# A ViT block on one core: image units before seam rows, GpSimd's mode work in smaller pieces, two states and the biases moved up

## The chip, the cores and the metric

The kernel runs on one core of a Trainium2 chip. Its time is the device time of one execution in microseconds; of several timed runs the median is given. The core has five engines with a queue each: TensorE (PE: matmuls; PEld is its weight load), VectorE (DVE), ScalarE (ACT), GpSimd (POOL) and SyncE (SP), which here only issues DMAs. The engines work side by side and wait for each other through semaphores.

## The reference, cut to what matters

```
gray  = x . (0.2989, 0.587, 0.114)              # x: 16 images, 3 x 256 x 256
edge  = (|conv(gray, sx)| + |conv(gray, sy)|)/2 # h: 16 x 256 x 256
xn    = layernorm(layernorm(h)) * gamma + beta
K     = Re(C . exp(Lambda * pos))               # 64 modes, 256 taps for 256 channels
h     = h + causal_conv(xn, K) + D * xn         # along the 256 rows
h     = h + FFN(layernorm(h))                   # ternary weights, int8-like activations
```

The convolution is exact and long: each of the 256 channels has its own filter of 256 taps.

## The kernel before

**Edge stage.** The rows of an image lie on the 128 partitions, two halves (s = 0, 1) to an image; a *unit* is one half of two images, and there are NU = 16 units. Every engine walks its own loop over k = 0 to 15, written out by hand, and in it the pieces for the filter are put at chosen k:

- SP issues the load of each unit's three colours (`load_unit`, L398) into one of UG = 4 buffers. From unit 4 on it first waits until the gray image of the unit four before it is done. In its queue lie, after units 0 to 3, nine small loads (`load_small`, L414 to L419: C for the modes, gamma, beta, D), then unit 4, four loads of seam rows (`load_seam`, L407), unit 5, four more of these, and units 6 to 15. Seam rows are the rows on both sides of the border between the two halves; the edge values of the two border rows are computed apart, on POOL (`seam_gray`) and DVE (`seam_taps`, `seam_sum`), stored to DRAM at u = 10 (L464) and patched into `h` by ACT's DMAs (`patch`, L885).
- ACT takes the red channel (`red`, L895), rounds the gray image to fp16 (`high_gray`, L903) and takes magnitudes (L915, L916). DVE adds green and blue (`to_gray`, L1497, L1502) and sums the two magnitudes into `h` (`edge_sum`, L1510; from unit 12 L1513 straight from PSUM). POOL makes the remainder of the rounding (`low_gray`, L668). PE does 18 matmuls to a unit (`edges`, L1129), into two pairs of PSUM banks; `edges(u)` waits for `low_gray(u)` and for `edge_sum(u-2)`, which frees its banks.
- Between these stand the pieces for the filter: on POOL `magnitudes` at k = 1, `seam_gray` at 2, `factors` (all 16 small operations) at 3, `turned` and `basis_terms` at 4, `channel_products` at 6, `mode_far` at 7; on DVE `mode_powers` at 2, the seam at 4, `mode_matrices` at 5, `mode_basis` at 6, `filter_taps` at 8, `state_weights` at 10, `filter_largest` at 11, `filter_parts` at 14 (it releases the store of the filter, L468); on PE the transposes at 3, 9, 10, 12 and `filter_products` at 7.
- From k = 7 on, DVE takes statistics of `h` (L1534), POOL makes scale and shift of a group of tokens, ACT normalizes (`token`, L930, L934: z32 and its fp16 part `zhi`) and POOL takes the remainder `zlo` (L674). The last group's scales are made on DVE (`token_scales`, up to L1555), and so are its last two tokens (L1566, L1570 zhi, L1572 zlo).

**Convolution stage.** There are NG = 16 groups of 16 channels. SP loads a group's Toeplitz blocks from DRAM (`load_toeplitz`, L442, two DMAs of 512 and 256 KB) into one of six slots, in order, with a transposing DMA of the ternary weights after groups 9 and 13 (`weight_transposed`, L476; each waits for ACT's signs, L995). PE does `near(g)` (48 matmuls to a group, L1221), then `natural(g-1)` (L1231 adds the far half through the state sum `ust`, L1235 turns back what ACT evicted, L983), and at eight places `state(i)` (six matmuls for 32 channels, L1203 to L1205). DVE multiplies the states by their weights (`state_products`, L1584), POOL adds the pair (`state_sum`, L743) and then the bias onto `h` (`add_bias`, two operations, L749). DVE adds a finished group to `h` (`add_tiles`, L1635) once `natural(g)` and the bias of its pair of groups are done; `natural(g)` waits for the add of group g-2, which frees its bank. `state(0)` runs right after the edge stage, `near(0)` when all `zlo` are done, `weight_total(0)` (L1152) and `state(1)` after `near(0)`. From g = 9 DVE also takes statistics over the first 160 channels (`head_stats`, L1646). Then comes the feed-forward part, which the change doesn't touch.

Of the kernel before, what the change touches and what calls it, by code (L numbers as in the profile page):

```python
# [8 lines left out]
def build_vit_block(nc, x, scharr, gamma, beta, lam_re, lam_im, c_re, c_im, d_skip, w_gate, w_up, w_down, out):  # L9
# [78 lines left out]
    with ctx:  # L88
# [242 lines left out]
        s_up = sem("s_up")  # L331
        s_silu = sem("s_silu")
        s_prod = sem("s_prod")
        s_am = sem("s_am")
# [11 lines left out]

        NSMALL = 9
        TAIL = NU
# [32 lines left out]
        def natural_bank(g):  # L381

            return bank[4 if g == NG - 1 else 6 + g % 2]

        def state_slot(i):

            return (early_p if i < 3 else state_p)[:, i % 2]

        @block.sync
        def _(sp):  # L390
# [17 lines left out]

            def load_small():

                for a, src in enumerate((c_re, c_im)):
                    for k in range(KC):
                        rows = src[k * P:(k + 1) * P, :].rearrange("p (a n) -> p a n", a=1).broadcast_to((P, 2, N))
                        sp.dma_start(cc[:, k, 2 * a:2 * a + 2, :], rows).then_inc(s_small, 16)  # L414
# [94 lines left out]
        def _(pool):  # L509
# [53 lines left out]

            def factors():

# [7 lines left out]
                tt(t2, decay, xi, ALU.mult)  # L573
                tt(gi, t1, t2, ALU.add)
                pool.wait_ge(s_inv2, 1)
                tt(gr, gr, inv, ALU.mult)
# [174 lines left out]
            for i in range(UB):  # L751
                state_sum(i)
                add_bias(i)

# [359 lines left out]
        def _(pe):  # L1114
# [18 lines left out]
            def modes_transposed():  # L1133
                pe.wait_ge(s_small, 16 * NSMALL)
                pe.wait_ge(s_sel, 5)
# [40 lines left out]
            for k in range(TAIL):  # L1176
                edges(k)
                if k == 3:
                    modes_transposed()
                if k == 7:  # L1180
                    filter_products()
                if k == 9:
                    powers_transposed()
                if k == 10:
                    largest_tap()
                if k == 12:
                    largest_spread()

            def state(i):

                if i == 0:
                    pe.wait_ge(s_sw, 1)
                    pe.wait_ge(s_h, NU - 1)
                    pe.wait_ge(s_zlo, NU // 2)
                ch = slice(UC * i, UC * i + UC)
                for k in range(2):
                    m = 2 * i + k
                    if m == 2:
                        pe.wait_ge(s_h, NU)
                    elif m >= 3:  # L1200
                        pe.wait_ge(s_sprod, m - 2)
                    hi, lo = (state_w[:, e, N * k:N * k + 2 * N] for e in range(2))
                    T.matmul(bank[m % 3], hi, zhi[:, 0:B, ch], start=True, stop=False)  # L1203
                    T.matmul(bank[m % 3], hi, zlo[:, 0:B, ch], start=False, stop=False)
                    T.matmul(bank[m % 3], lo, zhi[:, 0:B, ch], start=False, stop=True).then_inc(s_state, 1)  # L1205

            def near(g):
# [17 lines left out]
            def natural(g):  # L1225

                if g >= 2:
                    pe.wait_ge(s_cadd, g - 1)
                pe.wait_ge(s_ust, g // 2 + 1)
                dst = natural_bank(g).rearrange("p (c t) -> p c t", t=NT)  # L1230
                T.matmul(dst[:, :, B:], far_basis[:, :], ust[:, g // 2 % 3, CG * (g % 2):CG * (g % 2) + CG, :],  # L1231
# [112 lines left out]
        def _(dve):  # L1344
# [230 lines left out]
            def state_products(i):  # L1575
# [5 lines left out]
                for k in range(2):  # L1581
                    dve.wait_ge(s_state, 2 * i + k + 1)
                    weight = state_c[:, k, UC * i:UC * i + UC].rearrange("p (c b) -> p c b", b=1).broadcast_to((P, UC, B))
                    V.tensor_tensor(state_slot(i)[:, k].rearrange("p (c b) -> p c b", b=B), bank[(2 * i + k) % 3].rearrange("p (b c) -> p c b", b=B),  # L1584
                                    weight, op=ALU.mult).then_inc(s_sprod, 1)
# [9 lines left out]
            for k in range(TAIL):  # L1595
# [6 lines left out]
                if k == 2:  # L1602
                    mode_powers()
                if k == 4:
                    seam_taps()
                    seam_sum()
                if k == 5:
                    mode_matrices()
                if k == 6:
                    mode_basis()  # L1610
                if k == 8:
                    filter_taps()
                if k == 10:
                    state_weights()
                if k == 11:
                    filter_largest()
# [219 lines left out]
```

## Time and profile before

| | us |
|---|---|
| median of 3 runs | 270.11 (269.3 to 270.93) |
| the profiled execution | 272.77, its span 271.0 |
| edge stage: PE's first matmul to the end of `edges(15)` | 10.2 to 82.6 |
| gap up to `near(0)` | 82.6 to 93.9 |
| convolution: `near(0)` to the end of `natural(15)` | 93.9 to 155.2 |
| feed-forward part | 155.2 to 271.0 |

Each row below is a line of the profiled execution. In the timeline a line is "start, length, engine, line, operation, out<-in, xcount [idle time before it <- who ended it]", all times from the start of the span; merged instructions of one kind stand in one line. PE lengths contain the pipeline's latency, so that the step from one matmul's start to the next is the pace.

### The profile page before, as it was taken

What the parts mean: (1) busy time and instruction counts of PE and PEld (TensorE: products, weight loads), DVE (VectorE), ACT (ScalarE), POOL (GpSimd) and SP (SyncE); (2) the same over time, 40 slices, a digit from 0 to 9 for tenths busy, and PEclk for the clock granted to TensorE, in tenths of its full rate; (3) what the DMA queues carried; (4) which work ended last, traced back from release to release, by engine and by line L of the source; (5) the groups of instructions that cost most, each with busy time, mean ns of one, the idle gap of its engine ahead of it and who ended that gap; (6) DMA issues with size and microseconds to landing.
All of it is one profiled execution on the core that took longest, in us unless ns stands there. A gap on an engine that the chain in (4) does not pass through costs nothing. (4 is left out here: it accounts for less than half of the span.)

```text
span 271.0 us, 5476 instructions
## 1 busy us (share of the span) xinstructions
PE 227.2 (84%) x1862; PEld 135.5 (50%) x1862; DVE 225.6 (83%) x381; ACT 181.1 (67%) x308; POOL 198.9 (73%) x302
## 2 busy tenths in 40 slices
PE   0496987999994199999999758588979999999975
PEld 0142433544441166888777523255545666565654
DVE  3874895997899976756689999999996899999993
ACT  6443743469979846698962339949773996877733
POOL 8544779767989899997668256867897555977582
PEclk9999999999999559999999988999997999999999
DMA  6889966554459999999999400343449555558575
GB/s 194 268 216 249 343 202 194 176 185 146 148 203 186 218 217 218 216 195 220 217 186 205 35 2 0 48 83 74 101 86 157 120 130 138 116 119 173 123 155 168
DMA packets 78122, 43.55 MB, mean 161 GB/s; under 512 B 42509, under 2 KB 77709, under 8 KB 78095
## 3 DMA queue, kind: packets, MB, share of 16 engines
q1 hardware_dynamic: 78088, 43.22, 70.5%
q8 instruction: 12, 0.20, 0.3%
q14 instruction: 12, 0.10, 0.1%
q10 hardware_dynamic: 10, 0.03, 0.0%
HBM read 29.31 MB, written 4.49 MB: 125 GB/s over the span
## 5 line engine op out<-in xcount | busy, mean ns | idle before, releaser
L1129 PE MATMUL psum<-mixed,bparts 128*128 128x512 f16 x288 | 65.7, 387 | 14.8 <-POOL mixed L668 12.5
L1129 PEld LDWEIGHTS psum<-mixed,bparts 128*128 128x128 f16 x288 | 27.9, 98 | 50.7 <-POOL mixed L668 13.5
L815 POOL TENSOR_SCALAR toe<-toe,ptm 128x1024 f16<-128x1024 f32 x31 | 34.8, 1123 | 9.9 <-DVE ptm L1764 4.1
L1748 DVE TENSOR_TENSOR toe<-psum,raw 128x1024 f32<-128x1024 f32 x30 | 36.7, 1223 | 5.0 <-PE psum L1285 2.7
L1060 ACT ACTIVATE raw<-psum,gsc 128x1024 f32<-128x1024 f32 x32 | 35.8, 1118 | 2.6 <-PE psum L1285 1.4
L1285 PE MATMUL psum<-wgT,mixed 128*128 128x512 bf16 x128 | 34.5, 393 | 3.0 <-ACT raw L1060 3.0
L1752 DVE TENSOR_REDUCE ptm<-toe 128x1 f32<-128x1024 f32 x30 | 36.4, 1215 | 0.6
L1285 PE MATMUL psum<-wuT,mixed 128*128 128x512 bf16 x128 | 34.6, 395 | 0.0
L1221 PE MATMUL psum<-toe,zhi 128*32 128x128 f16 x448 | 26.6, 324 | 8.7 <-DVE zlo L1572 8.7
L1308 PE MATMUL psum<-wdT,toe 128*128 128x256 f16 x256 | 33.1, 273 | 0.0
L749 POOL TENSOR_TENSOR h<-h,bias 128x512 f32<-128x512 f32 x16 | 30.5, 1966 | 0.0
L1221 PEld LDWEIGHTS psum<-toe,zhi 128*32 128x32 f16 x448 | 23.7, 233 | 12.5 <-POOL zlo L674 9.2
L1308 PEld LDWEIGHTS psum<-wdT,toe 128*128 128x128 f16 x256 | 25.1, 98 | 5.0 <-issue 0.3
L1635 DVE SCALAR_TENSOR_TENSOR h<-psum,ksc,h 128x512 f32<-128x512 f32 (+2 forms) x17 | 16.4, 970 | 12.9 <-PE psum L1235 12.2
L1069 ACT ACTIVATE mixed<-psum,ysc 128x256 f32<-128x256 f32 x28 | 13.4, 478 | 19.9 <-PE psum L1308 15.1
L668 POOL TENSOR_TENSOR mixed<-gray_b,mixed 128x512 f16<-128x512 f32 x16 | 18.5, 1157 | 11.0 <-ACT mixed L903 10.8
L1221 PE MATMUL psum<-toe,zlo 128*32 128x128 f16 x224 | 22.1, 321 | 0.0
L983 ACT ACTIVATE mixed<-psum 128x512 f32<-128x512 f32 x16 | 9.7, 607 | 18.4 <-PE psum L1221 18.3
L1285 PEld LDWEIGHTS psum<-wuT,mixed 128*128 128x128 bf16 x128 | 12.9, 101 | 16.4 <-issue 2.2
L903 ACT ACTIVATE mixed<-gray_b 128x512 f16<-128x512 f32 x16 | 10.1, 631 | 14.6 <-DVE gray_b L1502 14.5
L1221 PEld LDWEIGHTS psum<-toe,zlo 128*32 128x32 f16 x224 | 19.1, 250 | 0.0
L831 POOL TENSOR_TENSOR h<-h,mixed 128x512 f32<-128x512 f32 x14 | 17.9, 1279 | 1.0
(216 smaller groups left out, 504.3 us busy)
## 6 DMA issues: line engine op xcount, KB each, us to landing
img<-in_x_dram SPq DMA_DIRECT2D x16, 768.0 KB, 6.7
toe<-filters SPq DMA_DIRECT2D x14, 512.0 KB, 9.5
out_dram<-h SPq DMA_DIRECT2D x32, 128.0 KB, 2.1
toe<-filters SPq DMA_DIRECT2D x14, 256.0 KB, 10.0
raw<-in_L_ffn_w_gate_dram SPq DMA_DIRECT2D x1, 1024.0 KB, 7.2
img<-in_L_ffn_w_up_dram SPq DMA_DIRECT2D x1, 1024.0 KB, 5.7
img<-in_L_ffn_w_down_dram SPq DMA_DIRECT2D x1, 1024.0 KB, 8.0
gray_b<-filters SPq DMA_DIRECT2D x2, 512.0 KB, 10.0
```

The costliest lines, as they stand in the source:

```text
L668: pool.tensor_tensor(gparts[:, u % PS, 1, :, 1:H + 1], gray[:, u % GS], gparts[:, u % PS, 0, :, 1:H + 1], op=ALU.subtract).then_inc(s_glo, 1)
L749: pool.tensor_tensor(h[:, t, ch], h[:, t, ch], bias[:, s:s + 1, ch].broadcast_to((P, B, UC)), op=ALU.add).then_inc(s_hb, 1)
L815: pool.tensor_scalar(pq[:, n % QR, :], prod[:, n % PR, :], ptm[:, 2, n % TR:n % TR + 1], HMAGIC, op0=ALU.mult, op1=ALU.add).then_inc(s_pq, 1)
L831: pool.tensor_tensor(h[:, n:n + 2, :], h[:, n:n + 2, :], ysb[:, n % YR:n % YR + 2, :], op=ALU.add).then_inc(s_out, 2)
L1060: nc.scalar.activation(gate[:, c % 2].rearrange("p (j n) -> p j n", j=2), psum[:, 0:2, :], ACT.Silu, scale=gsc[:, 0, bass.ds(n, 1)]).then_ ...
L1129: last = T.matmul(dst, bparts[:, bp, 3 * o + dx, :], gparts[:, u % PS, gp, :, dx:dx + H], start=(dx + i == 0), stop=(dx + i == 4))
L1221: last = T.matmul(psum[32 * j:32 * j + NT, 4 + g % 2, P * q:P * q + P], z[:, 0:NT, g * CG + c], blocks[:, c // CR, :, c % CR, e], start=(k ...
L1285: last = T.matmul(bank[b0 + j], xT[:, c % 2, k, :], w[:, k, IC // 2 * j:IC // 2 * (j + 1)], start=(k == 0), stop=(k == KC - 1))
L1308: last = T.matmul(dst, pT[:, c % QR, o, :], wdT[:, o, :], start=False, stop=(o == IC - 1))
L1635: return V.scalar_tensor_tensor(out=dst, in0=natural_bank(g).rearrange("p (c t) -> p t c", t=NT)[:, tiles], scalar=ksc[:, 4:5], in1=dst, o ...
L1748: V.tensor_tensor(prod[:, n % PR].rearrange("p (j n) -> p j n", j=2), psum[:, 2 + 2 * (n % 2):4 + 2 * (n % 2), :], gate[:, n % 2].rearrang ...
L1752: V.tensor_reduce(ptm[:, 0, n % TR:n % TR + 1], prod[:, n % PR, :], axis=AX.X, op=ALU.max, apply_absolute_value=True).then_inc(s_am, 1)
```

## The change

In words: SP's queue after units 0 to 3 becomes four loads of C (`load_modes`, with its own semaphore), unit 4, unit 5, four seam loads, unit 6, four seam loads, unit 7, the five other small loads, and the rest; the seam store stands after unit 11 instead of 10. POOL's `factors` is cut in two (`first_factors`, eight operations, at k = 2, the rest at 4); `seam_gray` goes to 3, `turned` to 5, `basis_terms` to 6, `channel_products` to 7, `mode_far` to 9. DVE and PE follow: nearly every piece one k later, `mode_matrices` at 4 ahead of the seam at 5. In the convolution `state(0)` waits for the last scales on DVE and is followed by `state(1)`, whose second bank is 7, ahead of `near(0)`; `near(0)` starts when all `zhi` are there and waits for `zlo` before its ninth matmul; `weight_total(0)` goes behind `near(1)`, and from index 5 on the states move up (`STATE_AT`). POOL does bias before sum from i = 3.

```diff
-    STATE_AT = {0: 1, 1: 2, 2: 3, 4: 4, 6: 5, 8: 6, 10: 7}
+    STATE_AT = {1: 2, 2: 3, 4: 4, 5: 5, 7: 6, 9: 7}
...
+        def state_bank(m):
+            return bank[7 if m == 3 else m % 3]
...
-            load_small()
-            for u in range(UG, NU):
+            load_modes()
+            load_unit(UG)
+            for u in range(UG + 1, NU):
                 load_unit(u)
-                if u < UG + 2:
-                    load_seam(range(2 * (u - UG), 2 * (u - UG) + 2))
-                if u == 10:
+                if u < UG + 3:
+                    load_seam(range(2 * (u - UG - 1), 2 * (u - UG - 1) + 2))
+                if u == UG + 3:
+                    load_small()
+                if u == 11:
                     sp.wait_ge(s_seam, 1)
...
+                if k == 2:
+                    first_factors()
                 if k == 3:
-                    factors()
-                if k == 2:
                     seam_gray()
                 if k == 4:
+                    factors()
+                if k == 5:
                     turned()
+                if k == 6:
                     basis_terms()
-                if k == 6:
+                if k == 7:
                     channel_products()
-                if k == 7:
+                if k == 9:
                     mode_far()
...
             for i in range(UB):
-                state_sum(i)
-                add_bias(i)
+                if i < 3:
+                    state_sum(i)
+                    add_bias(i)
+                else:
+                    add_bias(i)
+                    state_sum(i)
...
-                if k == 7:
+                if k == 8:
                     filter_products()
-                if k == 9:
+                if k == 10:
                     powers_transposed()
...
                 if i == 0:
                     pe.wait_ge(s_sw, 1)
-                    pe.wait_ge(s_h, NU - 1)
+                    pe.wait_ge(s_h, NU)
                     pe.wait_ge(s_zlo, NU // 2)
+                    pe.wait_ge(s_nr, CHAIN)
...
-                    for k, (z, e) in enumerate(((zhi, 0), (zlo, 0), (zhi, 1))):
+                    for k, (z, e) in enumerate(((zhi, 0), (zhi, 1), (zlo, 0))):
+                        if g == 0 and q == 0 and k == 2:
+                            pe.wait_ge(s_zlo, len(ACT_TOKENS))
+                            pe.wait_ge(s_zlod, len(DVE_TOKENS))
...
             state(0)
-            pe.wait_ge(s_zlo, len(ACT_TOKENS))
-            pe.wait_ge(s_zlod, len(DVE_TOKENS))
+            state(1)
+            pe.wait_ge(s_zhi, len(ACT_TOKENS))
+            pe.wait_ge(s_zhd, len(DVE_TOKENS))
             for g in range(NG):
                 near(g)
-                if g == 0:
+                if g == 1:
                     weight_total(0)
...
             state_products(0)
+            state_products(1)
```

## Rows read from the trace of the kernel before

**Rows 1.** Busy time in three stretches: stretch, length, each engine's busy time, granted clock, DMA share, GB/s.
```profile
10.00:83.00 73.00, 67.76 (x306) 30.34 (x306) 59.52 (x120) 44.65 (x83) 54.05 (x99) 1.00 0.69 210
94.00:152.00 58.00, 57.00 (x906) 44.52 (x906) 43.09 (x49) 38.59 (x38) 49.23 (x26) 0.93 1.14 203
90.00:92.00 2.00, 0.00 (x0) 0.00 (x0) 1.93 (x4) 1.97 (x4) 1.53 (x2) 0.50 1.12 214
```

**Rows 2.** PE in the edge stage, from the timeline: the three long stalls.
```profile
25.96 4.07 PE L1129 MATMUL psum<-mixed,bparts 128*128 128x512 f16 x18 [2.09 <-DVE h L1510]
...
39.75 4.08 PE L1129 MATMUL psum<-mixed,bparts 128*128 128x512 f16 x18 [0.90 <-POOL mixed L668]
...
45.25 4.08 PE L1129 MATMUL psum<-mixed,bparts 128*128 128x512 f16 x18 [1.42 <-POOL mixed L668]
```

**Rows 3.** The timeline of SP and ACT ahead of the first stall.
```profile
9.73 1.28 SPq L414 DMA_DIRECT2D cc<-in_L_attn_CI_dram  x2
13.68 0.43 SPq L398 DMA_DIRECT2D img<-in_x_dram  x1
14.15 4.54 SPq L407 DMA_DIRECT2D toe<-in_x_dram  x4
18.73 0.59 SPq L398 DMA_DIRECT2D img<-in_x_dram  x1
23.16 0.60 ACT L895 ACTIVATE psum<-img 128x512 f32<-128x512 f32 x1 [3.87 <-DMA img<-in_x_dram]
```

**Rows 4.** DVE's seam work, first and last row, and POOL ahead of the last two stalls.
```profile
33.24 1.42 DVE L1375 TENSOR_TENSOR toe<-toe,taps 128x576 f32<-128x576 f32 x2
36.47 0.23 DVE L1383 TENSOR_TENSOR toe<-toe 128x64 f32<-128x64 f32 x1
38.56 1.13 POOL L668 TENSOR_TENSOR mixed<-gray_b,mixed 128x512 f16<-128x512 f32 x1
44.06 2.60 POOL L668 TENSOR_TENSOR mixed<-gray_b,mixed 128x512 f16<-128x512 f32 x2
```

**Rows 5.** The gap before the convolution, timeline of DVE and PE.
```profile
88.65 0.17 DVE L1555 TENSOR_TENSOR nr<-psum,nr 128x8 f32<-128x8 f32 x1
92.36 0.69 DVE L1570 CAST zhi<-psum 128x512 f16<-128x512 f32 x1
93.88 0.39 PE L1221 MATMUL psum<-toe,zhi 128*32 128x128 f16 x4 [8.72 <-DVE zlo L1572]
```

**Rows 6.** PE between `near(0)` and `near(2)`, at half clock, and one state later, timeline.
```profile
95.93 1.01 PE L1152 MATMUL psum<-wsum,ones 128*128 128x1 f32 x4 [0.18 <-ACT tern L944]
96.80 0.59 PE L1203 MATMUL psum<-zhi,state_w 128*128 128x512 f16 x1
98.89 0.63 PE L1205 MATMUL psum<-zhi,state_w 128*128 128x512 f16 x1
101.29 1.22 PE L1231 MATMUL psum<-mixed,far_basis 128*128 128x256 f32 x2
102.30 0.77 PE L1235 MATMUL psum<-ident,mixed 128*128 128x128 f32 x4
...
113.25 0.70 PE L1231 MATMUL psum<-mixed,far_basis 128*128 128x256 f32 x2
113.78 0.60 PE L1235 MATMUL psum<-ident,mixed 128*128 128x128 f32 x4
```

**Rows 7.** Waits from 94 to 160 (total, times, longest), then PE's last row of the convolution.
```profile
POOL mixed L743 <- DVE z L1584: 7.2, 3, 3.2
PE psum L1231 <- DVE h L1635: 1.7, 3, 0.7
154.56 0.60 PE L1235 MATMUL psum<-ident,mixed 128*128 128x128 f32 x4
```

**Rows 8.** The last Toeplitz load: its issue in the timeline, its way to landing (DMA view).
```profile
141.23 0.64 SPq L442 DMA_DIRECT2D toe<-filters  x1
toe<-filters SPq DMA_DIRECT2D x1, 256.0 KB, 7.4
```

More of the change, by code:

```diff
@@ L332, in build_vit_block @@
         s_silu = sem("s_silu")
+        s_cc = sem("s_cc")
         s_prod = sem("s_prod")
@@ L345, in build_vit_block @@
         s_zero = sem("s_zero")
-        NSMALL = 9
+        NMODES = 2 * KC
+        NSMALL = 5
         TAIL = NU
@@ L407, in load_seam, with load_modes @@
                         sp.dma_start(seam_x[p:p + B, :, :, at:at + hi - lo], x[:, :, P - 2 + r:P + 1 + r, lo:hi]).then_inc(s_seamx, 16)
-            def load_small():
+            def load_modes():
                 for a, src in enumerate((c_re, c_im)):
@@ L413, in load_small @@
                         rows = src[k * P:(k + 1) * P, :].rearrange("p (a n) -> p a n", a=1).broadcast_to((P, 2, N))
-                        sp.dma_start(cc[:, k, 2 * a:2 * a + 2, :], rows).then_inc(s_small, 16)
+                        sp.dma_start(cc[:, k, 2 * a:2 * a + 2, :], rows).then_inc(s_cc, 16)
+            def load_small():
                 sp.dma_start(gamma_b[:, :], gamma.rearrange("(a n) -> a n", a=1).broadcast_to((P, H))).then_inc(s_small, 16)
@@ L562, in magnitudes, with first_factors @@
                 pool.tensor_tensor(mag[:, 1, :], euler[:, 2:], mag[:, 0, :], op=ALU.pow).then_inc(s_mag, 1)
-            def factors():
+            def first_factors():
                 pool.wait_ge(s_base, 1)
@@ L574, in factors @@
                 tt(gi, t1, t2, ALU.add)
+            def factors():
                 pool.wait_ge(s_inv2, 1)
@@ L1133, in modes_transposed @@
             def modes_transposed():
-                pe.wait_ge(s_small, 16 * NSMALL)
+                pe.wait_ge(s_cc, 16 * NMODES)
                 pe.wait_ge(s_sel, 5)
@@ L1179, in _ @@
                     modes_transposed()
-                if k == 7:
+                if k == 8:
                     filter_products()
-                if k == 9:
+                if k == 10:
                     powers_transposed()
-                if k == 10:
+                if k == 11:
                     largest_tap()
-                if k == 12:
+                if k == 13:
                     largest_spread()
@@ L1197, in state @@
                     m = 2 * i + k
-                    if m == 2:
-                        pe.wait_ge(s_h, NU)
-                    elif m >= 3:
+                    if m == 3:
+                        pe.wait_ge(s_kpair, 1)
+                    elif m > 3:
                         pe.wait_ge(s_sprod, m - 2)
                     hi, lo = (state_w[:, e, N * k:N * k + 2 * N] for e in range(2))
-                    T.matmul(bank[m % 3], hi, zhi[:, 0:B, ch], start=True, stop=False)
-                    T.matmul(bank[m % 3], hi, zlo[:, 0:B, ch], start=False, stop=False)
-                    T.matmul(bank[m % 3], lo, zhi[:, 0:B, ch], start=False, stop=True).then_inc(s_state, 1)
+                    T.matmul(state_bank(m), hi, zhi[:, 0:B, ch], start=True, stop=False)
+                    T.matmul(state_bank(m), hi, zlo[:, 0:B, ch], start=False, stop=False)
+                    T.matmul(state_bank(m), lo, zhi[:, 0:B, ch], start=False, stop=True).then_inc(s_state, 1)
             def near(g):
@@ L1229, in natural @@
                 pe.wait_ge(s_ust, g // 2 + 1)
+                if g == 1:
+                    pe.wait_ge(s_sprod, 4)
                 dst = natural_bank(g).rearrange("p (c t) -> p c t", t=NT)
@@ L1239, in _ @@
             state(0)
-            pe.wait_ge(s_zlo, len(ACT_TOKENS))
-            pe.wait_ge(s_zlod, len(DVE_TOKENS))
+            state(1)
+            pe.wait_ge(s_zhi, len(ACT_TOKENS))
+            pe.wait_ge(s_zhd, len(DVE_TOKENS))
             for g in range(NG):
                 near(g)
-                if g == 0:
+                if g == 1:
                     weight_total(0)
@@ L1583, in state_products @@
                     weight = state_c[:, k, UC * i:UC * i + UC].rearrange("p (c b) -> p c b", b=1).broadcast_to((P, UC, B))
-                    V.tensor_tensor(state_slot(i)[:, k].rearrange("p (c b) -> p c b", b=B), bank[(2 * i + k) % 3].rearrange("p (b c) -> p c b", b=B),
+                    V.tensor_tensor(state_slot(i)[:, k].rearrange("p (c b) -> p c b", b=B), state_bank(2 * i + k).rearrange("p (b c) -> p c b", b=B),
                                     weight, op=ALU.mult).then_inc(s_sprod, 1)
@@ L1604, in _ @@
                 if k == 4:
+                    mode_matrices()
+                if k == 5:
                     seam_taps()
                     seam_sum()
-                if k == 5:
-                    mode_matrices()
-                if k == 6:
+                if k == 7:
                     mode_basis()
-                if k == 8:
+                if k == 9:
                     filter_taps()
-                if k == 10:
+                if k == 11:
                     state_weights()
-                if k == 11:
+                if k == 12:
                     filter_largest()
```

## The prediction

> **What bounds the kernel now.** I read the page's slices and then the busy times by stretch. In the edge stage [rows 1] TensorE is busy 67.8 of 73 us at full clock (1.00), the other engines less, VectorE most of them with 59.5. So TensorE sets the pace, and what can be won there is what it waits. The timeline of TensorE shows where: between its 18 matmuls of a unit, which take 4.07 us, it stops three times, 2.09, 0.90 and 1.42 us, 4.41 in all [rows 2]. In the convolution [rows 1] it is busy 57.0 of 58, and the DMA engines too are full: their share is 1.14. So two things run there side by side, TensorE's own instructions and the stream of Toeplitz loads, and the later one wins. The last load is issued at 141.23 and lands 7.4 later, at 148.6 [rows 8]; by the listing of the timeline `near(15)` starts about 1 us after that. Between the stages lies a gap in which only VectorE's chain counts: scales done at 88.65 + 0.17 = 88.8, last fp16 part at 92.36 + 0.69 = 93.05, `near(0)` at 93.88 [rows 5].
>
> **The first stall (2.09).** It ends with VectorE's edge sum [rows 2], which stood in VectorE's queue behind unit 4's gray image, and this behind ScalarE's red channel, which waited 3.87 us for the image and ran at 23.16 [rows 3]. Unit 4 was issued only at 13.68, after the small loads: C is through at 9.73 + 1.28 = 11.0 [rows 3], the other five take 2.6 us of the queue. Unit 5 came at 18.73, because four seam loads (4.54 us, 1.1 each) stood before it [rows 3]. Now unit 4 goes at about 11.0 and unit 5 at 11.7; it waits for the second gray image, which is there by then. If unit 4 needs the same 9.5 us to land (23.16 less 13.68) it is there at 20.5; with fewer bytes ahead of it I take 18 to 20. ScalarE wants it at about 19.3, TensorE wants the edge sum that hangs on it at 23.87. That leaves over 2 us: the stall goes whole. What SP is made to do later: eight seam loads after unit 5 and 6 and five small loads after unit 7, some 10.6 us of issue between unit 4 and unit 8, done by about 24; unit 8 is wanted near 34. The seam store is behind unit 11, whose gray wait is over before the seam sums are. Cost: nothing, and if the cover fails the patch of the border rows comes late to VectorE's statistics, which now have `mode_basis` ahead of them.
>
> **The second and third stall (0.90, 1.42).** GpSimd's `low_gray` came at 38.56, behind the whole of `factors`, and the next at 44.06 behind `turned` and `basis_terms` [rows 4]; each of them is a block of 4.4 to 5.3 us with a `low_gray` of 1.13, more than TensorE's 4.07. In the new order the blocks are about 3.2 (`first_factors`), 3.8 (`seam_gray`), 1.9, 2.3, 2.1, 1.6 us with a `low_gray` between any two. Only the seam's, 3.8 + 1.13, is longer than a unit, and `low_gray` runs two units ahead, so 0.9 us is no matter. Both stalls go. What is late next is VectorE: its pieces are the same but they stand close, the seam (33.24 to 36.70, 3.5 us [rows 4]) with 2.1 us of gray and sum in one unit, then `mode_basis` with statistics, then `filter_taps` with statistics. 59.5 us of work in 73 - 4.4 = 68.6 is 0.87 [rows 1]; summed unit by unit it keeps up, with nothing to spare about k = 10. From both sides: nothing lost, or the last two stalls, 2.3, back in another place. I keep 0.4 of them. Edge stage: 4.41 - 0.4 = **4.0 us**.
>
> **The gap.** `near(0)` waits for fp16 parts only, ready at 93.05 instead of 93.8; the remainder is wanted from its ninth matmul on. But the two states now stand before it and start at 88.8, after a longer idle time of TensorE (82.6 to 88.8) and so at half clock: in 90 to 92 us the granted clock was 0.50 after TensorE had done nothing since about 85 [rows 1]. At that level a state matmul takes (98.89 - 96.80)/5 = 0.42 us [rows 6], the twelve 5.1, so `near(0)` starts at 88.8 + 5.3 = 94.1: 0.2 lost. The Trainium skill ("TensorE: Matmul & The Clock Gate", Part 1) calls the slow level the default that activity releases; the trace agrees, by the 0.50 just read. With the full level, 0.22 a matmul (4.07/18 [rows 2]), `near(0)` would start at 93.05, 0.8 won; the difference is too small to be a case of its own.
>
> **The convolution, TensorE's side.** `state(1)` goes from behind `near(0)`: six matmuls at 0.42, and the gap to the next instruction, 2.7 us [rows 6]. `weight_total(0)`, 1.0 [rows 6], moves by one group and costs the same; VectorE and ScalarE get the mean 3 us later, covered by ScalarE's slack, and the rounding is not wanted before the first transposing DMA. The matmuls of `near` are the same in number and shape: 0, with 0.1 either way for the order. Six states, sixteen groups stay. TensorE waited three times for VectorE's add at the end, 1.7 us together [rows 7], because head statistics, the last state products and GpSimd's last biases fell together there. The last state now comes at g = 9, and GpSimd, which waited 7.2 us in three places for products [rows 7], has its biases to do meanwhile and ends earlier. I take the 1.7 whole; bound below, 0. Sum: 2.7 + 1.7 - 0.2 = 4.2 us. The new wait of `near`'s bank users (`natural(1)` for the fourth product) is met: VectorE does products 0 and 1 back to back by about 99, and `natural(1)` comes at about 103.
>
> **The convolution, the stream's side.** The stream starts when the filter is stored, at k = 14 as before, so it moves with the edge stage and no further. Its end relative to that stays: `near(14)` and `near(15)` would come at about 143.9 and 146.8 on TensorE's side, but the last load lands at 148.6 [rows 8]. `near(15)` so starts at 148.7 and takes 1.9, then two `natural`, each 1.13 (113.25 to 114.38 [rows 6]): 148.7 + 1.9 + 2.3 = 152.9 less overlaps, 152.7. Before it was 154.56 + 0.60 = 155.16 [rows 7]. Gain **2.5 us**, not 4.2: the DMA engines take the place of TensorE. Bounds: 0 if the stream slips (its second transposing DMA waits for ScalarE's signs, which hang on evictions and on a mean that VectorE now makes after products that wait for GpSimd), 4.2 if it closes up.
>
> **Sum.** 4.0 + 2.5 = 6.5 us. The profiled execution took 272.77, so it would be 266.3. It lies 1% over the median of the timed runs, 270.11; from that, 263.6. The feed-forward part is untouched: 0.
>
> **The rivals.**
> - *VectorE becomes the pace in the edge stage.* For it: 0.87 busy and three clumps; against it: banks and gray buffers let it lag by two units. The last two stalls come back: 6.5 - 1.9 = 4.6, time 265.5. Chance 0.20.
> - *The stream slips or the adds stay late.* For it: a DMA share of 1.14 and the signs; against it: the signs' evictions come earlier. Convolution 0: gain 4.0, 266.1. Chance 0.13.
> - *Unit 4 isn't earlier, the change doesn't do what it says.* For it: the DMA engines' share is near 1 about there, so order of issue may not be order of landing. First stall stays: 6.5 - 2.1, 265.7. Chance 0.07.
> - *Both close up.* No residue, and the stream gains because SP no longer waits for `near(2)` and `near(3)`: 4.4 + 3.9 = 8.3, 261.8. Chance 0.13.
> - *Slower: the clock stays low in the convolution.* TensorE is idle longer, then runs short matmuls. A `natural` at half clock took 1.78 (101.29 to 103.07), at full 1.13 [rows 6], a state 2.5 against 1.3: over the whole convolution 16 x 0.65 + 6 x 1.2 = 17.6, less 0.7 that was paid before. It would give 263.6 + 16.9 = 280.5; it turns the sign once it lasts over 6.5/16.9 = 0.4 of the convolution, beyond group 6. Against it: in the trace the full level came back by 113 us at the latest, under the same matmuls [rows 6]. Chance 0.06.
>
> **The numbers.** The forecast, 263.6, has 0.41. Range 261.0 to 267.3: from just under the case of both closing up to just over the slipping stream, with residues of both stages. What a measurement of this kernel can tell from no change is about 0.5%, 1.35 us. Slower by more: 0.07, nearly all of it the clock. Within: 0.06, two of the losses together. Faster: 0.87.
>
> **What would show it.** Right: TensorE's edge matmuls without a stall over 0.5 us and ended near 78.5; ScalarE's fifth red channel without a wait for the DMA; twelve state matmuls at 0.42 before `near(0)`; `near(14)` or `near(15)` beginning right at a landing; no wait of L1231 for VectorE. Wrong: stalls of TensorE for L1510 between 40 and 60, a granted clock of 0.50 beyond 105, or GpSimd still waiting for L1584.

## The result: 266.72 us, 1.3% faster, and where it came from

The changed kernel takes 266.72 us (median of 4 runs, 266.01 to 266.83) against 270.14 in the runs beside it (269.3 to 270.93): ratio 0.9868, interval 0.9834 to 0.9903. That is 3.4 us less; forecast were 6.5. Its profiled execution took 266.83, span 265.0. The profiled execution of before that the prediction used, 272.77, was a slow one; a second one (b_again) took 268.77.

Busy time by stretch (stretch, length, PE, PEld, DVE, ACT, POOL with instruction counts, granted clock, DMA share, GB/s), changed kernel, against [rows 1]:

```profile
10.00:79.00 69.00, 68.19 (x306) 30.79 (x306) 59.48 (x119) 43.20 (x81) 53.13 (x98) 1.00 0.75 225
101.00:151.00 50.00, 48.86 (x772) 38.56 (x766) 39.94 (x49) 33.43 (x33) 38.80 (x21) 1.00 1.02 185
```

TensorE's 306 instructions of the edge stage fill 68.2 of 69 us, where they filled 67.8 of 73. Its timeline there has no stall left but 0.15; against [rows 2]:

```profile
10.25 18.48 PE L1151 MATMUL psum<-mixed,bparts 128*128 128x512 f16 x72 [10.25 <-POOL mixed L683]
28.56 0.82 PE L1160 MATMUL psum<-ident,cc 128*128 128x128 f32 x6
29.22 19.70 PE L1151 MATMUL psum<-mixed,bparts 128*128 128x512 f16 x90
...
58.21 0.33 PE L1166 MATMUL psum<-ident,toe 128*128 128x128 f32 x1 [0.15 <-POOL toe L657]
```

SP's queue and ScalarE's red channels, against [rows 3]: two units go out right behind C, and the fifth red channel, at 19.55, waits for nothing.

```profile
9.99 1.05 SPq L420 DMA_DIRECT2D cc<-in_L_attn_CI_dram  x2
11.08 3.33 SPq L404 DMA_DIRECT2D img<-in_x_dram  x2
14.45 2.69 SPq L413 DMA_DIRECT2D toe<-in_x_dram  x4
...
19.55 0.58 ACT L917 ACTIVATE psum<-img 128x512 f32<-128x512 f32 x1
```

The table gives the time between points of TensorE's timeline (us). "Edge stage" is from the first matmul to the end of `edges(15)`; "stops" is what it holds above 3.905 us a unit from `edges(1)` on, 2.6 of which are TensorE's own transposes and products. Not in the stops is the first unit, which took 5.5 to 6.8 us, by how early the granted clock rose to 1.00 (13.5 to 16.5 us). How the kernels differ stands with each experiment.

| kernel | edge stage | its stops | to `near(0)` | to `near(2)` | to the end of `natural(15)` | feed-forward | span |
|---|---|---|---|---|---|---|---|
| before, the profile shown above | 72.4 | 7.9 | 11.3 | 10.4 | 50.9 | 115.8 | 271.0 |
| before, second profile (b_again) | 70.8 | 5.9 | 11.3 | 9.2 | 51.0 | 114.1 | 267.0 |
| after | 68.3 | 3.0 | 12.4 | 8.7 | 51.0 | 114.3 | 265.0 |
| after, second profile | 67.8 | 3.0 | 12.1 | 10.1 | 50.0 | 114.5 | 264.6 |
| e_edge | 67.6 | 3.0 | 12.2 | 8.3 | 51.1 | 115.5 | 264.9 |
| e_conv | 72.3 | 6.8 | 11.6 | 8.1 | 51.2 | 114.3 | 267.7 |
| p_loads | 69.4 | 3.9 | 11.3 | 8.8 | 51.1 | 115.7 | 266.9 |
| p_pieces | 70.8 | 5.3 | 12.2 | 10.2 | 51.0 | 114.5 | 269.1 |
| x_early | 67.5 | 3.3 | 11.5 | 10.3 | 50.4 | 114.5 | 264.5 |
| x_early_start | 68.3 | 3.0 | 11.5 | 10.3 | 50.8 | 114.3 | 265.9 |
| x_late | 68.5 | 3.0 | 12.2 | 8.8 | 51.3 | 115.6 | 267.0 |
| x_start | 67.9 | 3.0 | 12.1 | 9.8 | 51.1 | 114.5 | 265.6 |
| a_clear | 67.7 | 3.3 | 11.8 | 9.9 | 50.6 | 114.4 | 264.7 |
| a_noload | 68.1 | 3.0 | 12.2 | 9.8 | 50.3 | 114.7 | 265.4 |

Two things are in it. The change's gain is the edge stage's: with both its load order and its pieces it takes 67.5 to 68.5 us in nine profiles, 68.0 in the mean; as it was before it takes 72.4, 70.8 and 72.3 in three (e_conv has it too). The gain is 2.8 to 4.4 us, by which of these is taken. And the convolution gives nothing: from `near(2)` to its end it takes 50.0 to 51.3 us in every kernel that was run, and in the changed kernel `near(0)` comes 0.8 to 1.1 us later behind the edge stage.

### The profile page after: what moved, and what is told of

It is laid out like the page before. It is cut to its first block and busy times, and to the rows that moved or that the text cites. A ratio compares the mean times of both kernels' runs of the same rounds, so it can differ in the third digit from the quotient of the medians.

```text
span 265.0 us, 5480 instructions
## 1 busy us (share of the span) xinstructions
PE 227.8 (86%) x1862; PEld 135.4 (51%) x1862; DVE 227.0 (86%) x381; ACT 179.7 (68%) x308; POOL 198.2 (75%) x302
## 3 DMA queue, kind: packets, MB, share of 16 engines
q1 hardware_dynamic: 78088, 43.22, 71.6%
## 5 line engine op out<-in xcount | busy, mean ns | idle before, releaser
L1151 PE MATMUL psum<-mixed,bparts 128*128 128x512 f16 x288 | 66.1, 391 | 10.2 <-POOL mixed L683 10.2
L1151 PEld LDWEIGHTS psum<-mixed,bparts 128*128 128x128 f16 x288 | 28.4, 99 | 45.5 <-POOL mixed L683 10.2
L1314 PE MATMUL psum<-wgT,mixed 128*128 128x512 bf16 x128 | 33.7, 387 | 3.0 <-ACT raw L1082 3.0
L1314 PE MATMUL psum<-wuT,mixed 128*128 128x512 bf16 x128 | 33.5, 385 | 0.0
L767 POOL TENSOR_TENSOR h<-h,bias 128x512 f32<-128x512 f32 x16 | 28.0, 1803 | 0.0
L1247 PE MATMUL psum<-toe,zhi 128*32 128x128 f16 x448 | 25.3, 327 | 0.0
L1665 DVE SCALAR_TENSOR_TENSOR h<-psum,ksc,h 128x512 f32<-128x512 f32 (+2 forms) x17 | 14.5, 860 | 11.9 <-PE psum L1263 8.7
L1247 PEld LDWEIGHTS psum<-toe,zhi 128*32 128x32 f16 x448 | 22.4, 238 | 4.0 <-issue 3.9
L1005 ACT ACTIVATE mixed<-psum 128x512 f32<-128x512 f32 x16 | 10.8, 676 | 17.9 <-PE psum L1247 17.9
L1247 PE MATMUL psum<-toe,zlo 128*32 128x128 f16 x224 | 22.2, 315 | 0.3 <-issue 0.3
L1314 PEld LDWEIGHTS psum<-wuT,mixed 128*128 128x128 bf16 x128 | 12.7, 99 | 15.7 <-issue 1.1
L1247 PEld LDWEIGHTS psum<-toe,zlo 128*32 128x32 f16 x224 | 18.5, 240 | 0.6 <-issue 0.6
L925 ACT ACTIVATE mixed<-gray_b 128x512 f16<-128x512 f32 x16 | 10.0, 627 | 12.5 <-DVE gray_b L1531 12.4
## 6 DMA issues: line engine op xcount, KB each, us to landing
toe<-filters SPq DMA_DIRECT2D x14, 256.0 KB, 10.1
```

Of the source, the lines that this page charges most:

```text
L767: pool.tensor_tensor(h[:, t, ch], h[:, t, ch], bias[:, s:s + 1, ch].broadcast_to((P, B, UC)), op=ALU.add).then_inc(s_hb, 1)
L1151: last = T.matmul(dst, bparts[:, bp, 3 * o + dx, :], gparts[:, u % PS, gp, :, dx:dx + H], start=(dx + i == 0), stop=(dx + i == 4))
L1247: last = T.matmul(psum[32 * j:32 * j + NT, 4 + g % 2, P * q:P * q + P], z[:, 0:NT, g * CG + c], blocks[:, c // CR, :, c % CR, e], start=(k ...
L1314: last = T.matmul(bank[b0 + j], xT[:, c % 2, k, :], w[:, k, IC // 2 * j:IC // 2 * (j + 1)], start=(k == 0), stop=(k == KC - 1))
L1665: return V.scalar_tensor_tensor(out=dst, in0=natural_bank(g).rearrange("p (c t) -> p t c", t=NT)[:, tiles], scalar=ksc[:, 4:5], in1=dst, o ...
```

## The experiments

**b_again: how typical is the profile that the prediction used?** The kernel before, unchanged.

> The kernel before, once more. The profiled execution of before took 272.77 us, 2.6 more than the median of its runs; the changed kernel's took 266.83, its median. Theory: the predicted 6.5 us were read off an execution that had 2.6 us that the usual one has not, so this profile has a span near 268.4 and the 2.6 us are missing from stages that the sum counted (edge stage under 82.5, or convolution under 61.3 long). Rival: they are missing from the feed-forward part alone (115.8 us there), and the sum for the stages was too large in itself.

Measured: 269.38 us (12 runs; the kernel before beside it 269.09), profiled execution 268.77, 4.0 us under the first. TensorE's three stalls of [rows 2] in this profile:

```profile
24.81 4.07 PE L1129 MATMUL psum<-mixed,bparts 128*128 128x512 f16 x18 [0.20 <-DVE h L1510]
...
38.50 4.08 PE L1129 MATMUL psum<-mixed,bparts 128*128 128x512 f16 x18 [0.81 <-POOL mixed L668]
...
43.98 4.08 PE L1129 MATMUL psum<-mixed,bparts 128*128 128x512 f16 x18 [1.41 <-POOL mixed L668]
```

The first stall is 0.20, not 2.09; the clock was low for 10.2 us about the convolution's start instead of 13.6. The other two stalls are those of before. Of the 4.0 us between the two executions of the same kernel 1.5 lie in the edge stage, 1.2 between `near(0)` and `near(2)`, and 1.7 in the feed-forward part, so both theory and rival are true in part. But 0.20 isn't the usual size of the first stall either: e_conv and p_pieces load in the old order, and there it is 1.07 and 0.76.

**e_edge and e_conv: one half of the change each.** e_edge is the changed kernel with every edit of the convolution taken back; e_conv is the kernel before with the convolution's edits alone, which are in part:

```diff
-    STATE_AT = {0: 1, 1: 2, 2: 3, 4: 4, 6: 5, 8: 6, 10: 7}
+    STATE_AT = {1: 2, 2: 3, 4: 4, 5: 5, 7: 6, 9: 7}
...
             state(0)
+            state(1)
...
-                if g == 0:
+                if g == 1:
                     weight_total(0)
```

> The edge stage's part of the change alone (order of loads, GpSimd's pieces, the pieces of VectorE and TensorE one k later), the convolution as before. Theory (stages add up): edge stage ends 4 us earlier, time 3 to 4 us under before, the convolution's part worth 0 or less. Rival (the convolution's part carries its forecast 2.5): 1 to 2 us under before.

> The convolution's part alone (two states ahead of the first group behind the last scales, fp16 parts first, weight total behind the second group, states moved up, biases ahead of sums), the edge stage as before. Theory: near 0, within 1 us of before, because the second product on VectorE and two memsets on GpSimd stand before the first state sum and TensorE waits for it. Rival (forecast): 2.5 us faster.

Measured: e_edge 266.92, ratio 0.9905 (0.9867 to 0.9942); e_conv 268.90, ratio 0.9985 (0.9954 to 1.0016). The edge half alone holds the gain within what can be told: 2.6 us by its ratio, between its theory (3 to 4) and its rival (1 to 2). The convolution's half, forecast at 2.5 us or 0.991, is not to be seen, as its theory had it.

**p_loads and p_pieces: the edge half split again.** p_loads is the kernel before with only SP's new order:

```diff
-            load_small()
-            for u in range(UG, NU):
+            load_modes()
+            load_unit(UG)
+            for u in range(UG + 1, NU):
```

and so on as in the change; p_pieces is e_edge with SP's old order: C, the other small loads, then units and seam rows as before.

> The kernel before with SP's queue of the change alone: C, unit 4, unit 5, then seam rows from unit 6 on, small loads behind unit 7, seam store behind unit 11. No engine's piece moves. My theory after the first experiments: unit 4's late landing was the profiled execution's own, and the queue is worth only what the first stall is in a common execution, 0.2 us; stalls two and three (0.9 and 1.4) stay, edge stage ends 71.0 us after its first matmul, ratio 0.997 to 1.002. Rival (the step of the prediction as written): the first stall of 2.1 us is in most executions, then the loads alone give 2 us, ratio 0.992. A second rival: the seam rows now come too late for GpSimd's seam_gray, which in this kernel still stands at k = 2: then POOL waits for the seam load before it and TensorE waits for low_gray near 35 us, a loss of up to 3 us.

> The edge part of the change with the old order of loads (all small loads, unit 4, four seam loads, unit 5, four seam loads, the rest), the convolution as before. My theory: cutting GpSimd's work gives what the edge stage gains, stalls two and three go, 2.3 to 2.7 us, ratio 0.990 to 0.992. Rival: loads and pieces need each other (GpSimd's first_factors at k = 2 and the late seam loads share the slack), then the pieces alone give under 1.3 us, ratio 0.995 or more.

Measured: p_loads 267.39 (12 runs), ratio 0.9923 (0.9898 to 0.9949); p_pieces 269.03 (12 runs), ratio 0.9991 (0.9962 to 1.0021). My theory fell, both ways: the order of the loads is what pays, and cutting GpSimd's work alone is worth nothing in the timed runs. In the timeline of p_loads one stall is left, that before `edges(7)`; the first is gone, and so is the one before `edges(6)` (0.81), though GpSimd's pieces stand where they stood:

```profile
29.73 11.88 PE L1137 MATMUL psum<-mixed,bparts 128*128 128x512 f16 x54
42.70 4.08 PE L1137 MATMUL psum<-mixed,bparts 128*128 128x512 f16 x18 [1.08 <-POOL mixed L676]
```

The link to `edges(6)` is GpSimd's seam. Unit 4's red channel, GpSimd's remainder of unit 4, its first seam operation and its remainder of unit 6, in b_again, then the last three in p_loads:

```profile
22.01 0.60 ACT L895 ACTIVATE psum<-img 128x512 f32<-128x512 f32 x1 [2.57 <-DMA img<-in_x_dram]
24.81 1.13 POOL L668 TENSOR_TENSOR mixed<-gray_b,mixed 128x512 f16<-128x512 f32 x1 [2.56 <-ACT mixed L903]
27.17 1.57 POOL L535 TENSOR_SCALAR toe<-toe 128x198 f32<-128x198 f32 x2 [1.24 <-DMA toe<-in_x_dram]
37.32 1.13 POOL L668 TENSOR_TENSOR mixed<-gray_b,mixed 128x512 f16<-128x512 f32 x1
```

```profile
23.17 1.13 POOL L676 TENSOR_TENSOR mixed<-gray_b,mixed 128x512 f16<-128x512 f32 x1 [0.73 <-ACT mixed L911]
26.04 1.57 POOL L543 TENSOR_SCALAR toe<-toe 128x198 f32<-128x198 f32 x2 [1.75 <-DMA toe<-in_x_dram]
36.03 1.12 POOL L676 TENSOR_TENSOR mixed<-gray_b,mixed 128x512 f16<-128x512 f32 x1
```

Unit 4's lateness puts GpSimd's remainder of it 1.6 us back (24.81 to 23.17), but in both kernels GpSimd is through with it before the seam rows land, and waits 1.24 and 1.75 us for them. With the five other small loads behind unit 7 the seam rows land 1.1 us earlier; the seam and `factors` follow, and the remainder of unit 6 stands at 36.03 instead of 37.32, in time for `edges(6)` at 37.56. So, by this pair of profiles, seam rows that land at 27.1 cost TensorE most of a microsecond ten microseconds later.

In p_pieces unit 4 is late as ever (ScalarE waits 3.70 us for it), but the pieces do what they were made for: five units run through from 30.86, and no stall stands before `edges(6)` or `edges(7)`. In their place are 0.37 us for an edge sum of VectorE and 0.71 us for GpSimd's powers:

```profile
26.08 4.07 PE L1145 MATMUL psum<-mixed,bparts 128*128 128x512 f16 x18 [0.76 <-DVE h L1526]
...
30.86 19.70 PE L1145 MATMUL psum<-mixed,bparts 128*128 128x512 f16 x90
...
52.25 7.97 PE L1145 MATMUL psum<-mixed,bparts 128*128 128x512 f16 x36 [0.37 <-DVE h L1526]
60.94 0.33 PE L1160 MATMUL psum<-ident,toe 128*128 128x128 f32 x1 [0.71 <-POOL toe L655]
```

In stops of the edge stage, against b_again: loads alone 5.9 to 3.9, 2.0 us; pieces alone 5.9 to 5.3, though its first stall is 0.56 longer; both 3.0, so that the pieces add 0.9 on top of the loads. But with the moved pieces VectorE's last scales start 6.97 us behind the end of `edges(15)` (after, e_edge, p_pieces), without them 6.10 (b_again, p_loads): the 0.9 is given back before `near(0)`. It is one copy of a border row on VectorE, just ahead of the last edge sum. VectorE's copy and GpSimd's remainder beside it, in b_again, after and p_pieces (p_loads is as b_again: 0.42, 1.0 us into the operation):

```profile
80.84 0.42 DVE L1522 COPY h<-toe 1x512 f32<-1x512 f32 x1
79.82 4.88 POOL L674 TENSOR_TENSOR zlo<-z,zhi 128x512 f16<-128x512 f32 x4
```

```profile
78.16 1.29 DVE L1551 COPY h<-toe 1x512 f32<-1x512 f32 x1
78.02 4.86 POOL L689 TENSOR_TENSOR zlo<-z,zhi 128x512 f16<-128x512 f32 x4
```

```profile
80.89 1.28 DVE L1538 COPY h<-toe 1x512 f32<-1x512 f32 x1
80.74 3.56 POOL L687 TENSOR_TENSOR zlo<-z,zhi 128x512 f16<-128x512 f32 x3
```

GpSimd's four operations run 1.2 us each. A copy that starts 1.0 us into one takes 0.42; one that starts 0.14 or 0.15 into it takes 1.28 or 1.29: in each it ends some 0.3 us after that operation. VectorE has only the same gaps between operations from that copy to the scales, 0.45 us together in both, so they move by the whole 0.87. The Trainium skill ("SBUF — State Buffer", Who interferes with whom) says that a VectorE copy in a two-port mode and a GpSimd operation exclude each other, the later one waiting for the whole of the other; the rows agree, with 0.42 against 1.28. It is a matter of phase, which no sum of durations shows.

**a_clear: GpSimd's two clears behind the first state sum.** In the changed kernel `natural(0)` waits 1.39 us for `state_sum(0)`, which stands behind two memsets. The changed kernel with them moved:

```diff
-            clear(4)
-            clear(5)
...
                     state_sum(i)
+                    if i == 0:
+                        pool.wait_ge(s_ust, 1)
+                        clear(4)
+                        clear(5)
```

> The changed kernel, with GpSimd's two memsets of the slots 4 and 5 (wanted by the fifth and sixth group only) behind the first state sum. In the changed kernel they stand at 90.53 to 94.95 before the sum at 95.03, and TensorE waits 1.4 us for it and then falls to half clock for 3.4 us. Theory (this wait ate the convolution's gain): 1.5 to 3 us under the changed kernel, no low clock around 98 us. Rival (TensorE or the loads bound the rest anyway): under 0.7 us.

Measured: 268.15, ratio 0.9944 (0.9908 to 0.9981), so rather slower than the changed kernel (0.9868 and 0.9891 in its two series). The theory fell, but not because the wait is harmless: the edit did not remove it. DVE, POOL and PE in its profile:

```profile
90.17 5.12 DVE L1614 TENSOR_TENSOR img<-psum,state_c 128x512 f32<-128x512 f32 x4
94.26 1.27 POOL L757 TENSOR_TENSOR mixed<-img 128x512 f32<-128x512 f32 x1 [4.55 <-DVE img L1614]
95.58 1.06 PE L1260 MATMUL psum<-mixed,far_basis 128*128 128x256 f32 x2 [1.59 <-POOL mixed L757]
```

GpSimd stands idle for 4.55 us until VectorE's first two products are through, and TensorE waits 1.59 us for the sum. The first product alone took 3.33 us, the three behind it 0.75 each. In the changed kernel the second product ended at 94.54 and the memsets at 94.95, so the memsets held the sum by 0.4 us at most. In all eight profiles with two states ahead of `near(0)` the first two products take 3.7 to 4.2 us together and `natural(0)` waits 1.4 to 1.9 us; where one state stands there they take 2.6 to 2.8 and it does not wait. What stretches a product is open: in a_clear GpSimd did nothing beside it. The clock falls again at 95.8, and `near(2)` starts at 99.63 (99.69 in the changed kernel).

**after_again, x_late, x_start: which end of the convolution's edits does what.** The changed kernel again; e_edge with the new `STATE_AT` behind its first states and GpSimd's biases ahead of sums; and the changed kernel with these two taken back. x_late against e_edge, then x_start against the changed kernel:

```diff
-    STATE_AT = {0: 1, 1: 2, 2: 3, 4: 4, 6: 5, 8: 6, 10: 7}
+    STATE_AT = {0: 1, 1: 2, 2: 3, 4: 4, 5: 5, 7: 6, 9: 7}
...
-    STATE_AT = {1: 2, 2: 3, 4: 4, 5: 5, 7: 6, 9: 7}
+    STATE_AT = {1: 2, 2: 3, 4: 4, 6: 5, 8: 6, 10: 7}
```

> The changed kernel once more, on one chip with the three beside it. Its stages against the second profile of before (edge stage ended at 81.3, convolution at 152.9, span 267.0): theory: edge stage ends near 78.6, convolution near 150.7, 2.5 to 3.4 us faster in the timed runs, with stops inside near(9), near(11) or near(13) again. Rival (those stops were chance): none of them here.

> Edge stage of the changed kernel, start of the convolution as before (state 0 at once, state 1 behind near(0), weight total behind near(0)), but the late part changed: states 5, 6, 7 at g = 5, 7, 9 and biases ahead of sums from i = 3. Theory (the late part gives 1.9 at the end by taking VectorE's adds off TensorE's path, and loses 1.3 in stops inside near and 0.5 at the second weight total): convolution's end within 1 us of that with the edge part alone (71.6 us after the edge stage's end). Rival (the late part is pure gain, the start is what loses): 1.5 to 2 us under it.

> The changed kernel with only the start of the convolution changed and the late part as before (states 5, 6, 7 at g = 6, 8, 10; sum before bias throughout). Theory (the start gives 0.5 from near(0) to near(2) and loses 1.1 ahead of near(0)): convolution's end 71.5 to 72.3 us after the edge stage's, no stops inside near(9) to near(13), and TensorE waits for VectorE's adds again, 1.7 us, at the end. Rival (the stops come from the start's shift of TensorE's program): stops there, over 1 us together.

Measured, on one chip with before at 270.10: 0.9891 (0.9850 to 0.9931), 0.9891 (0.9846 to 0.9936), 0.9862 (0.9817 to 0.9907). No part can be told from the whole. In x_start TensorE waits 1.9 us for VectorE's adds at the end, as before, in x_late 1.3, and in the changed kernel not at all; but that one stops for 0.2 to 1.0 us inside single `near` groups (in both profiles), which x_start and x_late don't. For after_again the theory held. In x_late the convolution ended 72.3 us behind the edge stage, within the 1 us, but without the stops and with waits for VectorE that its theory had taken away. In x_start waits and stops are as forecast, but the end came 73.0 us behind, not 71.5 to 72.3.

**a_noload: is it the stream?** The changed kernel without the Toeplitz loads of groups 6 to 15 (the product uses the blocks of the first six):

```diff
-                load_toeplitz(i)
-            weight_transposed(2)
+            weight_transposed(2)
```

> The changed kernel without the Toeplitz loads of groups 6 to 15: the output is wrong, groups 6 to 15 use the blocks already in their slots. It tells what those loads cost the engines. In the changed kernel 13 operations of GpSimd, 28 of VectorE and 8 of ScalarE are some 1.5 us longer than their usual length while the loads run, and none of ScalarE's in the other stages. Theory (the loads stretch them and hold up TensorE's instructions): from about 105 us on no stretched operation of ScalarE and no stop inside near, convolution 2 to 4 us shorter. Rival (VectorE and GpSimd stretch each other): VectorE's and GpSimd's stretched operations stay, the length too.

Measured: 267.19, one execution, convolution ended at 150.70 as in the changed kernel. With ten of sixteen groups' loads gone the convolution is no shorter, so the stream does not set its end. The theory fell in its length and in the stretched operations too: ScalarE still has five of 2.5 to 2.7 us between 101 and 150 that usually take 1.1, as many as the changed kernel. The stops inside `near` are absent, and TensorE waits 0.9 us for VectorE's adds instead. That loads cause the stops is a guess from one execution, and x_start, x_late and x_early_start have all the loads and no stops. The traces show one thing more: in the five profiles with such stops (after, after_again, a_clear, e_conv, x_early) each stop ends 2.6 to 2.9 us after a 16 KB packet of the DMA queue of instructions starts, as at 131.88 for the stop that ends at 134.72. The other profiles have such packets without a stop, so how they hang together stays open.

**x_early, x_early_start: the states at full clock.** The changed kernel without `state(0)`'s wait for VectorE's scales, and the same with x_start's edit on top:

```diff
                     pe.wait_ge(s_zlo, NU // 2)
-                    pe.wait_ge(s_nr, CHAIN)
```

> The changed kernel without state(0)'s wait for VectorE's last scales: both states run right behind edges(15) at full clock, as state(0) did before. My theory: the twelve state matmuls leave the gap, near(0) starts at the last fp16 part, 11.4 us behind edges(15) (12.4 in the changed kernel), but it and near(1) now run at half clock, which costs back 2.5 to 3.8 us of TensorE; state_sum(0) is there in time. Net within 0.5 us of the changed kernel before the convolution's end, ratio to before 0.987 to 0.992. Rival (half-clock states were the loss): 1.0 to 3 us better than the changed kernel, ratio 0.978 to 0.984, natural(15) ended 70 to 71 us behind edges(15).

> x_early with the old order from the third state on (states at g = 1, 2, 4, 6, 8, 10, and sums ahead of biases on GpSimd). My theory: the end then waits for VectorE's add (1.7 us) and it is as x_early or up to 1 us slower, ratio 0.987 to 0.995. Rival: the stops inside near(9), near(11) and near(13) come from the early states and go with them (1.35 us), which pays for the waits at the end: equal to x_early within 0.3 us.

Measured: 266.37, ratio 0.9898 (0.9857 to 0.9938), and 267.04, ratio 0.9901 (0.9863 to 0.9939). In x_early the twelve state matmuls run at 0.22, directly behind the edge stage, and `natural(0)` at half clock:

```profile
79.86 0.38 PE L1225 MATMUL psum<-zhi,state_w 128*128 128x512 f16 x1 [2.08 <-DVE h L1541]
80.08 0.38 PE L1226 MATMUL psum<-zlo,state_w 128*128 128x512 f16 x1
...
95.65 1.22 PE L1258 MATMUL psum<-mixed,far_basis 128*128 128x256 f32 x2 [1.70 <-POOL mixed L761]
```

`near(0)` comes 0.9 us earlier (11.5 behind `edges(15)` instead of 12.4), and `near(2)` 21.8 us behind it (21.1 and 22.2 in the two profiles of the changed kernel). Both ratios lie in their theories' ranges, and the rival of x_early (1 to 3 us better) fell: TensorE pays the low clock after its idle time on whichever work comes first. A version that beats the changed kernel was not found.

## Why the prediction was right in its sign and 3.1 us off

**Edge stage, 4.0: the size held for that pair of profiles, in part by luck.** 72.4 to 68.3 is 4.0. But the stops fell by 4.9 (7.9 to 3.0), 0.9 more than forecast, and the first unit took 0.9 longer (6.6 instead of 5.7 us), because the granted clock rose at 15.7 instead of 13.9. Against b_again the stage gains 2.5, against e_conv, whose edge stage is that of before, 3.9. ScalarE's fifth red channel waits for nothing, and the first stall "goes whole", as forecast; but its 2.09 is the largest of four executions in the old order (0.20, 0.76, 1.07). "Both stalls go" was right, and GpSimd's blocks were a cause of both: in p_pieces both are gone. The prediction missed that the second has another cause, the late seam rows (gone in p_loads with the blocks in place), and that with the old order of loads 1.1 us of stalls come back elsewhere.

**From profile to median.** For the profiled execution I forecast 266.3; it took 266.83. For the median I took the same 6.5 from 270.11 and came to 263.6. But the 2.66 us by which that execution lay over the median were in part the very stalls that the change removes and a longer low clock (10.4 instead of 9.2 us from `near(0)` to `near(2)`), and in part the feed-forward part (115.8 against 114.3), which the change doesn't touch; b_again has 114.1 there. The 5.9 us between the two profiled executions so made the forecast look nearly right, while the 2.5 us of the convolution in it never came: from the end of `edges(15)` to the end of `natural(15)` it is 72.6 and 71.6 us in the profiles of before, 72.1 and 72.2 in those of the changed kernel. That step is the largest error. A sum read off a long execution must not be subtracted from a median, and one read off a short execution not either: against b_again's 268.77 the changed kernel's 266.83 is 1.9, against the medians' 3.4 and, in a second series, 2.9.

**The gap, 0.2: mis-sized, it was 1.1.** What I worked out there held:

```profile
85.56 0.17 DVE L1584 TENSOR_TENSOR nr<-psum,nr 128x8 f32<-128x8 f32 x1
```

```profile
85.87 0.59 PE L1226 MATMUL psum<-zhi,state_w 128*128 128x512 f16 x1 [7.27 <-DVE nr L1584]
...
90.51 0.54 PE L1228 MATMUL psum<-zhi,state_w 128*128 128x512 f16 x1
90.98 0.56 PE L1247 MATMUL psum<-toe,zhi 128*32 128x128 f16 x8
```

Twelve states at half clock, 85.87 to 90.98, are 5.1 us, and `near(0)` stands 5.25 behind the scales (forecast 5.3). The rest, 0.87, is VectorE's last scales coming later behind `edges(15)`. The rival "VectorE becomes the pace" looked for it in TensorE's stalls; it came in the gap, through one stretched copy.

**`state(1)` out from behind `near(0)`, 2.7: fell.** From `near(0)` to `near(2)` the changed kernel takes 8.7 and 10.1 us in its two profiles, before took 10.4 and 9.2. In the first profile two things stand against it, at `natural(0)` and `state(2)`; PE, then POOL:

```profile
96.35 0.70 PE L1259 MATMUL psum<-mixed,far_basis 128*128 128x256 f32 x2 [1.39 <-POOL mixed L761]
...
97.84 0.63 PE L1228 MATMUL psum<-zhi,state_w 128*128 128x512 f16 x1
98.27 0.64 PE L1226 MATMUL psum<-zhi,state_w 128*128 128x512 f16 x1
```

```profile
90.53 2.85 POOL L679 MEMSET toe<- 64x1024 f32 x1
92.94 2.01 POOL L679 MEMSET gray_b<- 64x1024 f32 x1
95.03 1.26 POOL L761 TENSOR_TENSOR mixed<-img 128x512 f32<-128x512 f32 x1
```

TensorE came to `natural(0)` 1.39 us ahead of the state sum, and soon after the granted clock fell once more, from 97.65 to 101.1, so that `state(2)` ran at 0.43 a matmul (0.22 at full clock): 1.1 us. I had taken what stands behind `near(0)` to move up by what was removed, and had put the wait of `natural` for the state sum at nothing (I asked only for the fourth product). The two products, 3.8 us together here, are what the sum came behind; the memsets added 0.4 at most. No run with two states ahead of `near(0)` is without this wait, so what it costs by itself is not shown.

**The waits at the end, 1.7: right, and given back.** TensorE's waits for VectorE's add are gone, against [rows 7]; its one wait for another engine of over 0.3 us from 91 to 151 is this (total, times, longest):

```profile
PE psum L1259 <- POOL mixed L761: 1.4, 1, 1.4
```

GpSimd no longer waits for products either (7.2 us before). In their place come 0.25 us that the third `weight_total` waits for VectorE, and stops inside `near(9)`, `near(11)` and `near(13)`, which take 0.2, 0.5 and 0.7 us longer than their neighbours. The second of them, with no releaser:

```profile
134.72 0.41 PE L1247 MATMUL psum<-gray_b,zhi 128*32 128x128 f16 x4 [0.19 <-issue]
```

**The stream sets the end: wrong.** The last Toeplitz load, against [rows 8], lands 8.1 us after its issue, at 144.0:

```profile
toe<-filters SPq DMA_DIRECT2D x1, 256.0 KB, 8.1
```

`near(15)` starts at 146.53, so it did not wait; TensorE waited for no load in the convolution. a_noload agrees. The DMA share of 1.14 in [rows 1], read as a full stream, was no limit on this chain.

**Clock, slower:** the rival did not come true; from 101 to 151 the granted clock was 1.00.

## What to carry to other kernels

Take the profile more than once before subtracting stalls from a median: what differs between two executions of one kernel is not the change's to win, and the first stall here was 0.20, 0.76, 1.07 or 2.09 us. A late load is paid where its delay ends up, here with the seam rows on GpSimd and ten microseconds on, so follow the queue behind the wait and not only the engine that stalls. Work moved out of a chain only pays if everything behind it is ready earlier too, and TensorE's low clock after idle time is paid by whichever instructions come first. After an edit that is to remove a wait, look whether the wait is gone before concluding what it was worth.

## What the runs showed that I had not expected

- A 1x512 copy of VectorE took 0.42 us or 1.28 us, by its start within a GpSimd operation of 1.2 us beside it.
- The granted clock fell a second time, from 97.65 to 101.1, 7 us after it had come back and after TensorE had idled 1.39 us; five of the six profiles with both states between the scales and `near(0)` have such a fall, within 95.8 to 101.1; e_conv has none.
- ScalarE got unit 4's image at 22.01 in one profile of the kernel before and at 23.16 in the other, and waited for it in both (2.6 and 3.9 us); TensorE's stall was 0.20 and 2.09. e_conv had it at 23.21, and a stall of 1.07: TensorE's own first unit had taken a microsecond more.
- One product of VectorE (128x512, fp32) took 3.33 us with GpSimd idle, and 0.75 us three times behind it.
